# First cross-attention of a 12-layer Perceiver: scores one batch ahead, keys two, maximum as a tree, squares folded on GpSimd

**Profile.** The page is one execution under the profiler, slowest core; times in us unless marked ns, Lnnn a source line. Parts: engine busy times, 40 slices in busy tenths (PEclk is TensorE's granted clock), DMA queues, the critical chain, the costliest instruction groups (busy, mean ns, idle before and its releaser), DMA issues.

```text
span 563.2 us, 6842 instructions; the slowest of 8 cores (552.9 to 563.2 us)
## 1 busy us (share of the span) xinstructions
PE 376.2 (67%) x2478; PEld 293.7 (52%) x2478; DVE 361.2 (64%) x856; ACT 193.7 (34%) x375; POOL 180.2 (32%) x152
## 2 busy tenths in 40 slices
PE   0589698997824154399986769799984250481357
PEld 0279688887721141267765645468873120481334
DVE  4746987975789976546896632544564479916344
ACT  1233344442213753325551033245552141001422
POOL 5310344555508900013432029914442005211000
PEclk9856798997876555557998568759995565555559
DMA  8971133100030000299100000000006400000000
GB/s 217 306 236 48 48 93 94 49 3 0 1 92 1 0 1 0 83 353 335 79 2 1 0 1 2 0 1 1 1 1 246 176 0 0 1 0 0 0 2 3
DMA packets 5908, 34.84 MB, mean 62 GB/s; under 512 B 1249, under 2 KB 2066, under 8 KB 5106
## 3 DMA queue, kind: packets, MB, share of 16 engines
q1 hardware_dynamic: 5104, 34.26, 18.7%
q10 hardware_dynamic: 770, 0.13, 0.2%
HBM read 34.25 MB, written 0.03 MB: 61 GB/s over the span
## 4 chain that ended last, share of the span: by engine, by line
PE 52%; DVE 35%; issue 5%; ACT 4%; DMA 4%; DVEq 0%; ACTq 0%
PE banks L710 6%; PE banks L743 5%; DMA room<-room 3%; PE banks L1485 3%; DVE room L2345 3%; DVE room L2342 2%; PE banks L1506 2%; PE banks L1736 2%; PE banks L1522 2%; PE banks L1507 2%; PE banks L1508 2%; DVE room L529 2%; PE banks L1526 2%; PE banks L1523 2%; DVE st L249 1%
## 5 line engine op out<-in xcount | busy, mean ns | idle before, releaser
L1319 POOL TENSOR_TENSOR room<-room 128x768 bf16<-128x768 f32 (+1 forms) x24 | 40.7, 1696 | 122.1 <-ACT room L1358 99.7
L1381 DVE TENSOR_REDUCE room<-banks 128x1 f32<-128x512 f32 x64 | 35.2, 586 | 30.4 <-PE banks L1485 29.8
L1357 ACT ACTIVATE room<-banks 128x768 bf16<-128x768 f32 (+1 forms) x32 | 27.7, 866 | 44.5 <-PE banks L1508 42.8
L451 POOL TENSOR_TENSOR room<-room 128x1792 f32<-128x1792 f32 x7 | 23.5, 3358 | 56.6 <-ACT room L617 56.6
L710 PE MATMUL banks<-room 97*128 97x128 f32 x208 | 34.0, 338 | 4.8 <-DMA room<-room 3.7
L710 PEld LDWEIGHTS banks<-room 97*128 97x128 f32 x208 | 32.7, 249 | 6.3 <-issue 6.2
L1506 PE MATMUL banks<-room,ctxT_hi 97*128 97x256 bf16 x104 | 31.3, 301 | 1.0 <-issue 1.0
L1507 PE MATMUL banks<-room,ctxT_hi 96*128 96x256 bf16 x104 | 31.3, 301 | 0.0
L1508 PE MATMUL banks<-room,ctxT_lo 96*128 96x256 bf16 x104 | 31.1, 299 | 0.0
L1522 PE MATMUL banks<-room,ctx_hi 128*97 128x256 bf16 x104 | 26.7, 289 | 6.1 <-DVE room L1392 6.1
L522 DVE TENSOR_TENSOR room<-banks,room 128x1024 f32<-128x1024 f32 (+1 forms) x16 | 17.4, 1091 | 20.1 <-PE banks L743 13.9
(11 more groups left out here) (548 smaller groups left out, 990.6 us busy)
## 6 DMA issues: line engine op xcount, KB each, us to landing
room<-in_ctx_rows SPq DMA_DIRECT2D x10, 637.0 KB, 10.8
room<-in_moe SPq DMA_DIRECT2D x1, 6144.0 KB, 28.9
room<-in_ctx_T SPq DMA_DIRECT2D x9, 624.0 KB, 5.2
room<-in_moe SPq DMA_DIRECT2D x1, 4100.0 KB, 17.3
room<-in_l1s SPq DMA_DIRECT2D x1, 2048.0 KB, 9.5
room<-in_l1x SPq DMA_DIRECT2D x1, 1920.0 KB, 30.2
room<-in_l2x SPq DMA_DIRECT2D x1, 1920.0 KB, 33.1
room<-in_moe_b SPq DMA_DIRECT2D x1, 1024.0 KB, 19.3
```

The source lines that it names most:

```text
L1319: eng.tensor_tensor(pl[k % 3][:, 0:n, :], pf[k % 2][:, 0:n, :], ph[k % 3][:, 0:n, :], ALU.subtract).then_inc(sem, 1)
L1357: s.activation(ph[k % 3][:, 0:n, :], S_[k % 2][0:KP, 0:n, :], ACT.Exp).then_inc(f["x_ph"].sem, 1)
L1381: v.tensor_reduce(pm[:, u // 4, u % 4:u % 4 + 1], unit_bank(b, u)[:, 0:n], AX.X, ALU.max).then_inc(f["x_red"].sem, 1)
```

**Starting point.**

| what | value |
|---|---|
| time, median of 3 runs | 565.12 us (565.01 to 565.96) |
| the profiled execution | 564.94 us, span of its slowest core 563.2 us |
| spans of the 8 cores | 552.9 to 563.2 us |
| busy in the span | PE 376.2 us (67%), DVE 361.2 (64%), ACT 193.7 (34%), POOL 180.2 (32%) |
| the chain that ended last | PE 52%, DVE 35%, issue 5%, ACT 4%, DMA 4% |

**Task.**

```python
def _layernorm(x, axis=-1, eps=1e-05):
    m = jnp.mean(x, axis=axis, keepdims=True)
    v = jnp.var(x, axis=axis, keepdims=True)
    return (x - m) / jnp.sqrt(v + eps)

x = x + _L0_xattn_ref(ctx_768, _layernorm(x, axis=-1), mask_BxS2_bk0, ...)   # context, latents, mask
...  # eleven more layers

DIM_IN, DIM_LAT, DIM_HEAD = (96, 128, 64)     # two heads
    def layernorm(x, g, b):
        mu = jnp.mean(x, axis=-1, keepdims=True)
        var = jnp.mean((x - mu) ** 2, axis=-1, keepdims=True)
        return (x - mu) * jax.lax.rsqrt(var + LN_EPS) * g + b

    def rmsnorm(x, gamma):
        norm = jnp.sqrt(jnp.sum(x * x, axis=-1, keepdims=True)) * x.shape[-1] ** (-0.5)
        return x / jnp.maximum(norm, RMS_EPS) * gamma
    b, n, _ = x.shape
    m = latents.shape[1]
    xn = layernorm(x, ln_x_g, ln_x_b)
    ln = layernorm(latents, ln_l_g, ln_l_b)
    q = ln @ Wq.T
    kv = jnp.concatenate([xn @ Wkv.T, ln @ Wlkv.T], axis=1)
    k, v = (kv[..., :INNER], kv[..., INNER:])
    split_heads = lambda t: t.reshape(t.shape[0], t.shape[1], HEADS, DIM_HEAD).transpose(0, 2, 1, 3)
    q, k, v = (split_heads(q), split_heads(k), split_heads(v))
    qn = rmsnorm(q, qn_g) * SCALE
    kn = rmsnorm(k, kn_g)
    attn = jnp.einsum('bhid,bhjd->bhij', qn, kn)
    full_mask = jnp.pad(mask, ((0, 0), (0, m)), constant_values=True)
    attn = jnp.where(full_mask[:, None, None, :], attn, -jnp.finfo(attn.dtype).max)
    attn = jax.nn.softmax(attn, axis=-1)
    out = jnp.einsum('bhij,bhjd->bhid', attn, v)
    out = out.transpose(0, 2, 1, 3).reshape(b, m, INNER)
    return out @ Wo.T + bo
```

**Patch.** TensorE's loop gets a new order: the scores of batch b+1, the transposed maxima of b, the keys of b+2, the broadcast of b, the weighted sum of b-1. The variances and deviations go one batch further ahead, and ScalarE's loop is put in the matching order. The maximum over the 14 chunks becomes five dense maxima (7 chunks with 7, 3 with 3, then single ones), in two spare tiles. GpSimd adds the upper 32 squares of each head to the lower 32, so VectorE sums 32 instead of 64. The broadcast multiply of the diagonal takes a tensor operand instead of a scalar one, and the first batch of a special case in the weighted sum goes.

```diff
--- before.py
+++ after.py
@@ -316,7 +316,8 @@
     lat2 = late.take(NT * D).rearrange("p (t d) -> p t d", d=D)
     latT = tmp.take(B * KP).rearrange("p (b k) -> p b k", b=B)
     latr = spare.take(B * P).rearrange("p (b d) -> p b d", b=B)
-    qsq, qinv = late.take(TOK), late.take(TOK)
+    q2 = late.take(2 * TOK)
+    qsq, qinv = q2[:, 0:TOK], q2[:, TOK:2 * TOK]
     qn = spare.take(TOK)
     keys_w = tmp.take(P)
     wall = tmp.take(B * P).rearrange("p (b n) -> p b n", n=P)
@@ -338,6 +339,7 @@
     ksum, kln = (late.take(2 * (NCH + 1)).rearrange("p (c h) -> p c h", h=2)[0:KP] for _ in range(2))
     kinv = [late.take(2 * (NCH + 1)).rearrange("p (c h) -> p c h", h=2)[0:KP] for _ in range(2)]
     mxp, mq, mdiag = late.take(P)[0:KP], late.take(1), late.take(P)
+    m7, m3 = (t.rearrange("p (c n) -> p c n", n=P)[0:KP] for t in (q2[:, 0:7 * P], qn[:, 0:3 * P]))
     mrow = late.take(P)[0:KP]
     O, OL = (spare.take(B * P).rearrange("p (b n) -> p b n", n=P) for _ in range(2))
     zsel, zlat = late.take(S), late.take(CW)
@@ -353,7 +355,7 @@
     ln1 = layernorm(g, g.x, lat, 1e-5, nt=NT)
     ln2 = layernorm(g, lat, lat2, 1e-5, nt=NT, out_T=latT[:, :, 0:S], gain=g.col("l0x_gl"), shift=g.col("l0x_bl"), bank=4)
     f = flags(g, l0_zero=1, l0_pool_w=1, l0_lat_zero=1, l0_mask=1, l0_bo=1,
-              c_var=B, c_std=B, c_stdT=B, c_stdT_sb=B, c_scaled=B, k_mm=NKS * B, k_sq=NKS * B, k_sum=B, k_inv=B,
+              c_var=B, c_std=B, c_stdT=B, c_stdT_sb=B, c_scaled=B, k_mm=NKS * B, k_sq=NKS * B, k_fold=B, k_sum=B, k_inv=B,
               s_mm=NGS * B, s_ready=NGS * B, s_max=B, s_maxT=B, s_diag=B, s_mb=B, s_mrow=B, s_shift=B - 1, s_last=1, s_p=B, o_mm=B, o_sb=B)
     f = steps(g, f, rows_T="l0_wT l0_latT", products="q_mm q_ss l0_F l0_F_lat l0_o0 l0_y0 l0_o1 l0_y1", dve_step="l0_wsum q_max q_ready l0_F_dve l0_norm0 l0_norm1",
               act_step="l0_w_act q_sq l0_latr q_inv l0_F_act")
@@ -439,17 +441,33 @@
         e.wait_ge(f["l0_wsum"].sem, f["l0_wsum"](1))
         p.tensor_tensor(g.x[:, :, :], g.x[:, :, :], W("bo")[:, None, :].to_broadcast([P, NT, D]), ALU.add).then_inc(f["l0_bo"].sem, 1)
         e.wait_ge(f["l0_bo"].sem, f["l0_bo"](1))
-        for b in range(B):
+
+        def scaled(b):
+
             e.wait_ge(f["c_std"].sem, f["c_std"](b + 1))
             p.tensor_tensor(rows[b % RB][:, :, 0:DC], rows[b % RB][:, :, 0:DC], rstd[b % 4][:, :, None].to_broadcast([KP, NCH, DC]),
                             ALU.mult).then_inc(f["c_scaled"].sem, 1)
             e.wait_ge(f["c_scaled"].sem, f["c_scaled"](b + 1))
-            if b >= 1:
-
-                e.wait_ge(f["s_mrow"].sem, f["s_mrow"](b))
-                t = s[(b - 1) % 3]
-                p.tensor_tensor(t, t, mrow[:, None, :].to_broadcast([KP, NCH + 1, P]), ALU.subtract).then_inc(f["s_shift"].sem, 1)
-                e.wait_ge(f["s_shift"].sem, f["s_shift"](b))
+
+        def key_fold(b):
+
+            e.wait_ge(f["k_sq"].sem, f["k_sq"](NKS * (b + 1)))
+            q = ksq[b % 2].rearrange("p c (h d) -> p (c h) d", h=2)
+            p.tensor_tensor(q[:, :, 0:32], q[:, :, 0:32], q[:, :, 32:64], ALU.add).then_inc(f["k_fold"].sem, 1)
+
+        def shift(b):
+
+            e.wait_ge(f["s_mrow"].sem, f["s_mrow"](b + 1))
+            t = s[b % 3]
+            p.tensor_tensor(t, t, mrow[:, None, :].to_broadcast([KP, NCH + 1, P]), ALU.subtract).then_inc(f["s_shift"].sem, 1)
+            e.wait_ge(f["s_shift"].sem, f["s_shift"](b + 1))
+
+        scaled(0)
+        key_fold(0)
+        for b in range(B - 1):
+            key_fold(b + 1)
+            scaled(b + 1)
+            shift(b)
 
     def dve(e):
         ln, v = g.link["dve"], nc.vector
@@ -487,11 +505,11 @@
 
         def key_sums(b):
 
-            e.wait_ge(f["k_sq"].sem, f["k_sq"](NKS * (b + 1)))
+            e.wait_ge(f["k_fold"].sem, f["k_fold"](b + 1))
             e.wait_ge(f["c_std"].sem, f["c_std"](b + 1))
             if b >= 1:
                 e.wait_ge(f["k_inv"].sem, f["k_inv"](b))
-            ln(v.tensor_reduce(ksum, ksq[b % 2].rearrange("p c (h d) -> p c h d", h=2), AX.X, ALU.add))
+            ln(v.tensor_reduce(ksum, ksq[b % 2].rearrange("p c (h d) -> p c h d", h=2)[:, :, :, 0:32], AX.X, ALU.add))
             v.tensor_tensor(ksum, ksum, floor[b % 3][:, :, None].to_broadcast([KP, NCH + 1, 2]), ALU.max).then_inc(f["k_sum"].sem, 1)
             e.wait_ge(f["k_sum"].sem, f["k_sum"](b + 1))
 
@@ -507,8 +525,9 @@
             i = v.tensor_copy(wall[0:DC + 1, :, S * h:S * h + S], g.ps[0:DC + 1, 2 + h, :].rearrange("p (b q) -> p b q", b=B))
         i.then_inc(f["l0_F_dve"].sem, 1)
         variances(1)
+        variances(2)
         key_sums(0)
-        variances(2)
+        variances(3)
 
         def scores(b, j):
 
@@ -526,14 +545,19 @@
             e.wait_ge(f["s_ready"].sem, f["s_ready"](NGS * (b + 1)))
             if b >= 1:
                 e.wait_ge(f["s_maxT"].sem, f["s_maxT"](b))
-            v.tensor_reduce(mxp, s[b % 3].rearrange("p c q -> p q c"), AX.X, ALU.max).then_inc(f["s_max"].sem, 1)
+            t = s[b % 3]
+            ln(v.tensor_tensor(m7, t[:, 0:7, :], t[:, 7:14, :], ALU.max))
+            ln(v.tensor_tensor(m3, m7[:, 0:3, :], m7[:, 3:6, :], ALU.max))
+            v.tensor_tensor(m3[:, 0, :], m3[:, 0, :], m3[:, 1, :], ALU.max)
+            ln(v.tensor_tensor(m3[:, 2, :], m3[:, 2, :], m7[:, 6, :], ALU.max))
+            v.tensor_tensor(mxp, m3[:, 0, :], m3[:, 2, :], ALU.max).then_inc(f["s_max"].sem, 1)
 
         def query_max(b):
             e.wait_ge(f["s_maxT"].sem, f["s_maxT"](b + 1))
             ln(v.tensor_reduce(mq, misc[:, 0:KP], AX.X, ALU.max))
             if b >= 1:
                 e.wait_ge(f["s_mb"].sem, f["s_mb"](b))
-            v.tensor_scalar(mdiag, g.ident, mq, None, ALU.mult).then_inc(f["s_diag"].sem, 1)
+            v.tensor_tensor(mdiag, g.ident, mq.to_broadcast([P, P]), ALU.mult).then_inc(f["s_diag"].sem, 1)
 
         for b in range(B):
             for j in range(NGS):
@@ -542,8 +566,8 @@
             if b + 1 < B:
                 key_sums(b + 1)
             query_max(b)
-            if b + 3 < B:
-                variances(b + 3)
+            if b + 4 < B:
+                variances(b + 4)
 
         e.wait_ge(f["s_mrow"].sem, f["s_mrow"](B))
         t = s[(B - 1) % 3]
@@ -646,23 +670,24 @@
         inverses(0)
         deviations(2)
         deviations_T(2)
+        for i in range(NKS):
+            squares(1, i)
+        deviations(3)
         for b in range(B):
-            if b + 1 < B:
-                for i in range(NKS):
-                    squares(b + 1, i)
-            if b >= 1:
-                inverses(b)
-            if b >= 3:
-                sums_out(b - 3)
-            if b >= 1:
-                max_rows(b - 1)
-            if b >= 1 and b + 2 < B:
-                deviations(b + 2)
-                deviations_T(b + 2)
+            if b + 3 < B:
+                deviations_T(b + 3)
+            if b >= 2:
+                sums_out(b - 2)
             if b >= 1:
                 probs(b - 1)
-        sums_out(B - 3)
-        max_rows(B - 1)
+            if b + 1 < B:
+                inverses(b + 1)
+            if b + 2 < B:
+                for i in range(NKS):
+                    squares(b + 2, i)
+            max_rows(b)
+            if b + 4 < B:
+                deviations(b + 4)
         probs(B - 1)
         sums_out(B - 2)
         g.cosine_keys["act"](e)
@@ -691,9 +716,9 @@
                 e.wait_ge(f["l0_latr"].sem, f["l0_latr"](1))
             if b == 1:
                 e.wait_ge(f["c_stdT_sb"].sem, f["c_stdT_sb"](1))
-            if b >= 3:
-
-                e.wait_ge(f["s_mrow"].sem, f["s_mrow"](b - 2))
+            if b >= 4:
+
+                e.wait_ge(f["s_mrow"].sem, f["s_mrow"](b - 3))
             t.transpose(misc[0:NCH, 256:256 + KP], std, g.ident[0:KP, 0:KP]).then_inc(f["c_stdT"].sem, 1)
 
         def keys(b):
@@ -749,7 +774,7 @@
         def max_T(b):
             e.wait_ge(f["s_max"].sem, f["s_max"](b + 1))
 
-            e.wait_ge(f["c_stdT_sb"].sem, f["c_stdT_sb"](min(b + 3, B)))
+            e.wait_ge(f["c_stdT_sb"].sem, f["c_stdT_sb"](min(b + 4, B)))
             if b >= 1:
                 e.wait_ge(f["s_mrow"].sem, f["s_mrow"](b))
             t.transpose(misc[:, 0:KP], mxp, g.ident[0:KP, 0:KP]).then_inc(f["s_maxT"].sem, 1)
@@ -767,9 +792,6 @@
                 e.wait_ge(f["o_sb"].sem, f["o_sb"](b))
             for c in range(NCH):
                 t.matmul(OB[0:CW, 0:P], rows[b % RB][:, c, :], s[b % 3][:, c, :], start=c == 0, stop=False)
-                if b == B - 2 and c == 0:
-
-                    max_bcast(B - 1)
             t.matmul(OB[0:CW, 0:P], zlat[0:S, :], s[b % 3][0:S, LAT, :], start=False, stop=True)
             t.matmul(OB[:, P:2 * P], latr[0:S, b, :], s[b % 3][0:S, LAT, :], start=True, stop=True).then_inc(f["o_mm"].sem, 1)
 
@@ -796,19 +818,19 @@
         for j in range(NGS):
             scores(0, j)
         deviations_T(2)
+        keys(1)
         for b in range(B):
```

(19 more changed lines are left out.)

**Forecast.** TensorE was to bound the first cross-attention: 52 us, plus 78 of work, 2 closing, 3 of waits and 6 for first batches and slower products, ends near 141 instead of 157.7, some 16 less: 549 us, range 541 to 558.

**Effect.** Change in run time: +2.5%.

The changed kernel takes 578.41 us (median of 4 runs, 578.09 to 582.7) against 565.45 us before (median of 4): ratio 1.0247, 95% interval 1.0197 to 1.0296. It is 13 us slower, where 549 was predicted.

What follows compares the result with a forecast made beforehand.

Steps and rivals of the forecast that it cites:

- the keys' wait for the maximum: First cross-attention: TensorE's waits of 0.69, 0.77 and 0.15 us in the best batch's 12.65 hang on VectorE's maximum.
- the added batch of distance: First cross-attention: one batch more between producer and use in both waits, the maximum's and the deviations' 3.80 us transfer.
- 11.0 for TensorE: First cross-attention: TensorE's work per batch at the high clock, about 11.0 us, the limit once VectorE is relieved.
- VectorE's two reliefs: First cross-attention: tree of maxima and halved key sums together take 1.5 to 1.8 us a batch off VectorE.
- The tree: VectorE's maximum in the first cross-attention: five steps over 1,664 columns take 2.4 to 2.8 us instead of 3264 ns.
- strongest way to a slower end: GpSimd's fold, queued behind the shift, delays the inverse norms; TensorE stalls at low clock: 569 us; slower ends 0.04.
- The fold: GpSimd in the first cross-attention: 1.7 us on an engine idle half a batch, halving VectorE's 2007 ns key sums.
- The 6 us allowed for the first batches and slower products: First cross-attention: 6 us added to the stage's end for the first batches and products at the slower clock.

**Why the prediction was wrong.**

**The limit.** The prediction took the keys' wait for the maximum for TensorE's limit and the added batch of distance for its cure. That held. With the new order alone, without tree and fold, the kernel took 557.86 us against 566.13, ratio 0.9833 (0.9776 to 0.989), and the stage ended 10 us earlier in the median of the cores. A batch took 11.35 us, where 12.65 was the best before, and 10.93 in the later batches, where TensorE was the limit; the prediction had counted 11.0 for TensorE. The size was too large: 16 us were forecast for the whole change, and some 8 came. Neither of VectorE's two reliefs brought anything, so VectorE stayed the limit in three batches, but 0.35 us in each of three are only about 1 us; where the rest of the missing 8 lies is open.

**The tree, the step that failed.** The maximum over the 14 chunks as five steps was priced at 2.4 to 2.8 us from a dense operation of 1792 columns, against 3264 ns for the sweep, and so counted as a gain of half a microsecond or more a batch. Alone the five steps do take 2.53 us: with GpSimd's three passes (subtraction of the maximum, fold of the squares, scaling of the rows) cut to one chunk of 13 or 14, that is the sum of their medians. In the changed kernel, beside GpSimd's full passes, they took 51.7 us for the eight batches, 31.5 more than 8 x 2.53; the two trees of the eight that met no pass took 2.55 and 2.54 us. **This is the main cause of the slowdown: each step reads two operands from SBUF, and such an instruction of VectorE and a pass of GpSimd do not run together.** Whichever of the two is running finishes its whole instruction first. Five steps meet three passes, so up to three whole passes (3.36, 2.10 and 2.27 us where they ran undisturbed) go into the tree, which lasted 9.38 us in the batch at 80 us. That batch took 16.49 us, where the best before took 12.65.

Two undoings show its size. With the sweep put back and all else kept the kernel took 559.64 us instead of 578.41. With the tree alone in the old kernel it took 573.5 instead of 566.13, ratio 1.013 (1.0069 to 1.0192). The tree is dearer in the changed kernel than in the old: there the subtraction, the fold and the scaling pass stand one behind the other, just where the tree runs. How much of this is the new order and how much the fold's pass was not taken apart.

That the 2.53 us fell into the forecast range is partly luck. The 2832 ns held a wait; undisturbed the same operation takes 2.03 us, from which 1,664 columns would be an estimated 1.9 us. The remaining 0.6 us, presumably the starts of five steps, made up for the wait that the price had in it.

The Trainium skill, page "SBUF — State Buffer", section "SBUF: two separate sides", has this as a rule: the port pair that VectorE and GpSimd share is an exclusive lock; between a VectorE instruction with two SBUF inputs and a GpSimd one that reads SBUF, whichever starts first holds it for its whole instruction, and the other waits. The trace of the changed kernel agrees: a 128-column step that began while GpSimd's scaling pass ran ended 0.15 us after that pass.

**Where the prediction had the clue.** It named "both engines hinder each other in SBUF" as part of its strongest way to a slower end, at 569 us, set it down to the fold and not to the tree, and gave all slower ends a chance of 0.04. It could have been priced from the profile before. GpSimd's scaling pass ran from 87.31 to 89.59 us there, inside the sweep from 87.03 to 90.32, so a tree in its place was likely to meet it:

```profile
87.03 3.29 DVE L529 TENSOR_REDUCE room<-room 128x128 f32<-128x1792 f32 x1
87.31 2.28 POOL L444 TENSOR_TENSOR room<-room 128x1248 f32<-128x1248 f32 x1
```

And the very operation that priced the tree, the last batch's subtraction with 2832 ns, showed the wait itself. Its timeline in the kernel before, from 142.5 to 150 us:

```profile
144.08 1.56 POOL L214 CAST key_mask_terms<-room 1x1664 bf16<-1x1664 uint8 x1
...
144.69 2.83 DVE L550 TENSOR_TENSOR room<-room 128x1792 f32<-128x1792 f32 x1 [0.89 <-ACT room L617]
```

The subtraction starts at 144.69 while GpSimd's conversion of the mask runs, which ends at 145.64, and is done 1.88 us later, at 147.52. With the sweep put back in the changed kernel the same operation took 2.03 us.

**The fold.** Half of the key sums' 2007 ns was to go, and nearly that did: they took 1081 ns. The fold itself was put at 1.7 us and at an engine that is idle for half of a batch; it took 2.10 undisturbed, and that engine lay on the path. With the sweep put back, the chain of waits ran from GpSimd's subtraction (3.37 us) to its fold (2.12), to VectorE's key sums (1.10) and the next instruction (1.14), over ScalarE to the next subtraction, 11.41 us a round. That next instruction, 28 columns with two SBUF operands, met GpSimd's scaling pass and took 1.12 us where it takes 0.19 alone. So the fear in the strongest way to a slower end, the fold queued behind the subtraction and the inverse norms late, came true as well, at a smaller price: the new order with the fold (559.64 us) and without it (557.86 us) can't be told apart.

**The start and the slowest core.** The 6 us allowed for the first batches and slower products were not always enough. In the run with GpSimd's passes cut, the slowest core had a granted clock of 0.50 from 40 to 60 us and did 87 products there where another did 134 at 1.00; its stage ended 11.7 us later, and that core is the time of the kernel. A second core had 0.57 there, and its stage ended 9.0 us later. Why their clock rose later is open. In the changed kernel a lower clock also came behind the tree: after a wait of 2.84 us TensorE's granted clock was 0.50, and its next 26 products took 5.75 us; in that batch the chain of waits stayed on VectorE all the same.

**What to carry to other kernels.**

Before a reduction of VectorE with one SBUF operand is cut into dense steps with two, look in the timeline at what GpSimd does in that stretch: the price of a step is its own time plus the rest of GpSimd's running instruction, and each further step can meet a further pass. Work moved onto GpSimd has the same price on VectorE's other two-operand instructions, small ones included, and it can put GpSimd into a ring of waits that it was not in: follow the chain through the moved work before its time is counted as free. A new order and a new form of an operation should be judged apart: here the order won 8 us, and the tree in that order lost 19.

**What the runs showed of the hardware.**

- VectorE instructions with two SBUF operands and GpSimd's tensor operations alternated by whole instructions: 128 columns took 0.29 us alone and up to 3.33 beside GpSimd, 384 columns 0.56 and up to 3.60. GpSimd's side waits too: its fold took 2.10 us in the batches whose tree it did not meet, and 2.83 in others.
- Two other kinds of VectorE instructions were not held up by the same passes. The sweep, a reduction with one SBUF operand of 1792 columns, took 3.22 us with GpSimd idle and 3.29 to 3.35 beside its passes. The scores' 1024 columns, with one operand in PSUM and one in SBUF, took 1225 ns in the mean both in the kernel before and with the sweep put back, where the subtraction ran beside them.
- A scalar operand in place of a second tensor is no safe sign. In the kernel before, the multiplication of the diagonal, a tensor and a scalar both in SBUF, took 0.89 us instead of 0.29 once, beside a fill of GpSimd (1.48 us from 142.24), and ended at 143.80, 0.08 us after it.
